# First-product chunks of a dense block inside the entry of a two-layer expert kernel, its outputs in four banks, and the first loads in another order

## What was changed

The eight chunks of block 0's first product (`dense_chunk`) are issued in steps 7, 9, 11, 13, 15, 16, 17 and 18 of the entry, into banks 3 and 4, with their activations on ACT one step later into `hid_first`, a buffer of its own. Dummy products stay in steps 3 to 6 alone. The per-batch weights have a bank each; DVE adds the base to two of them before the entry and to the other six in steps 1 to 3, and takes the sums of absolute values of the generators in steps 4 and 5. The output products (`first_outputs`) go to banks 0 to 3, with the ranks after the second tile. DVE takes all four output tiles in a row (`take_abel`), beside the first polynomial steps, and does what uses them (`use_abel`) before the last polynomial step. The first loads are issued in another order. Blank lines are left out of the diff.

```diff
@@ -303,6 +303,9 @@
         bsT = setup[:, D:2 * D]
         wbaseT = setup[:, 2 * D:4 * D]
         bsw = units[:, 5, :].rearrange("p (b o) -> p b o", b=B)
+        hid_first = units[:, 4:6, :].rearrange("p s n -> p (s n)").rearrange("p (c t) -> p c t", c=2 * HC)
         masks = units[:, 0:2, :].rearrange("p s n -> p (s n)")
@@ -444,6 +447,9 @@
         LOG_ONE = 128.0
         LOG_SLACK = 5 * 12.0 + 1
         EARLY = EXPERTS[0]
+        CHUNK_STEP = (7, 9, 11, 13, 15, 16, 17, 18)
         LOGIT_BANK = (7, 6)
@@ -464,23 +470,28 @@
             sp.dma_start(crep[:, :], cond).then_inc(s_cond, 16)
             sp.dma_start(setup[:, 0:4 * D], lora).then_inc(s_cond, 16)
-            sp.dma_start(A_, gens).then_inc(s_gens, 16)
-            sp.dma_start(row[:, :], rows).then_inc(s_rows, 16)
-
-            def load_x(g):
-
+            def load_x_cols(g):
                 at = slice(g * GROUP, (g + 1) * GROUP)
                 sp.dma_start(x_all_t[:, at, :, :].rearrange("p t k j -> p t (k j)"),
                              x_cols[at, :, :].rearrange("t p n -> p t n")).then_inc(s_xt[g], 16)
+            def load_x_rows(g):
+                at = slice(g * GROUP, (g + 1) * GROUP)
                 sp.dma_start(res[:, at, :], x_rows.rearrange("(t p) d -> p t d", p=P)[:, at, :]).then_inc(s_x[g], 16)
-            load_x(0)
+            load_x_cols(0)
+            sp.dma_start(row[:, :], rows).then_inc(s_rows, 16)
             sp.dma_start(con[:, :], consts).then_inc(s_small, 16)
             sp.dma_start(col[:, :], cols).then_inc(s_small, 16)
-            load_x(1)
+            load_x_rows(0)
+            load_x_cols(1)
+            sp.dma_start(A_, gens).then_inc(s_gens, 16)
             sp.dma_start(AT_, gens_t).then_inc(s_gens_t, 16)
+            load_x_rows(1)
             for g in range(2, NGROUPS):
-                load_x(g)
+                load_x_cols(g)
+                load_x_rows(g)
             for s in range(6):
                 sp.dma_start(units[:, 8 + s, :], units0[s]).then_inc(s_dense0 if s < 2 else s_units0, 16)
@@ -725,6 +736,11 @@
                                              bias=abel_dot[:, t:t + 1]).then_inc(s_sig, 1)
+                    if l == 0 and st.k - 1 in CHUNK_STEP:
+                        c = CHUNK_STEP.index(st.k - 1)
+                        act.wait_ge(y.dh, c + 1)
+                        nc.scalar.activation(hid_first[:, c, :], ps[3 + c % 2][:, :], ACT.Gelu,
+                                             bias=ab1[:, c:c + 1]).then_inc(y.da, 1)
                     g, odd = divmod(st.k - SQUARE_AT - 1, 2)
                     if l == 0 and not odd and 0 <= g < GENS:
                         act.wait_ge(s_prod, g + 1)
@@ -806,9 +822,6 @@
             def dense(l, blocks, after_routed, between=None):
                 y = L[l]
-                if l == 0 and not after_routed:
-                    act.wait_ge(y.norm, NT)
-                    act.wait_ge(s_res, NT)
                 if after_routed:
                     for s in range(2):
                         act.wait_ge(y.ostore[s], 16 * ((TILES[l] + 1 - s) // 2))
@@ -818,15 +831,11 @@
                         if between and c == 4:
                             between(l)
                         act.wait_ge(y.dh, 2 * HC * i + c + 1)
-                        if l == 0 and not after_routed and c == 2 * HC - 1:
-                            act.wait_ge(s_qzero[0], 16)
                         if l == 0:
                             nc.scalar.activation(hid_col[:, c, :], ps[2 + c % 4][:, :], ACT.Gelu,
                                                  bias=ab1[:, c:c + 1]).then_inc(y.da, 1)
                         else:
                             nc.scalar.activation(hid_col[:, c, :], ps[2 + c % 4][:, :], ACT.Silu).then_inc(y.da, 1)
-                        if l == 0 and not after_routed and c >= GENS:
-                            scale(A_, 7, c - GENS)
                 if len(blocks) == 1:
                     one(blocks[0])
@@ -837,7 +846,9 @@
             entry(0)
             scale_squares()
             route_exp(0)
-            dense(0, range(DENSE_BEFORE[0]), False, ranks)
+            for g in range(GENS):
+                scale(A_, 7, g)
+            ranks(0)
             exponentials()
             routed(0)
             dense(0, range(DENSE_BEFORE[0], NBLK), True)
@@ -855,6 +866,10 @@
         def _(dve):
             V = nc.vector
+            def add_base(b):
+                dve.wait_ge(s_weffmm, b + 1)
+                V.tensor_tensor(weff[:, b, :, :].rearrange("p k o -> p (k o)"), ps[b][:, :], wbaseT, ALU.add).then_inc(s_weff, 1)
             def prepare():
                 V.memset(zeros, 0.0).then_inc(s_zero, 1)
                 V.memset(logits[:, :, :], -1e30).then_inc(s_prep, 1)
@@ -867,12 +882,8 @@
                 dve.wait_ge(s_prep, 4)
                 for b in range(B):
                     V.tensor_scalar(bsw[:, b, :], bsT, c2[:, b:b + 1], None, ALU.mult).then_inc(s_bsw, 1)
-                for b in range(B):
-                    dve.wait_ge(s_weffmm, b + 1)
-                    V.tensor_tensor(weff[:, b, :, :].rearrange("p k o -> p (k o)"), ps[b % 4][:, :], wbaseT,
-                                    ALU.add).then_inc(s_weff, 1)
-                    if b in (B // 2 - 1, B - 2):
-                        norms(A_, b // (B // 2), 4, s_gens, 16)
+                for b in range(2):
+                    add_base(b)
                 dve.wait_ge(s_rows, 16)
             def entry(l):
@@ -881,6 +892,11 @@
                 E = EXPERTS[l]
                 def step(st):
+                    if l == 0 and 1 <= st.k < B // 2:
+                        add_base(2 * st.k)
+                        add_base(2 * st.k + 1)
+                    if l == 0 and 4 <= st.k < 6:
+                        norms(A_, st.k - 4, 4, s_gens, 16)
                     if st.has(q + 2):
                         s, t = st.slot(q + 2), st.tile(q + 2)
                         dve.wait_ge(y.pow, t * POW_STEPS[l] + 2)
@@ -918,7 +934,7 @@
                         after(dve, y.norm, st, q, 2)
                         if l == 0:
                             after(dve, s_res, st, q, 2)
-                            stat.then(V.scalar_tensor_tensor(c_row[:, s, :], ps[t % 4][:, 0:D], 1.0, r("b_base"),
+                            stat.then(V.scalar_tensor_tensor(c_row[:, s, :], ps[t % 3][:, 0:D], 1.0, r("b_base"),
                                                              ALU.mult, ALU.add, accum_out=row_sum[:, s:s + 1]))
                             stat.then(V.tensor_scalar(neg_mean[:, s:s + 1], row_sum[:, s:s + 1], -1.0 / D, None, ALU.mult))
                             stat.did(V.scalar_tensor_tensor(g_row[:, s, :], c_row[:, s, :], neg_mean[:, s:s + 1], r("ln_g"),
@@ -1090,11 +1106,13 @@
                 dense_begun(0)
+                dve.wait_ge(s_id2, 16)
+                dve.wait_ge(L[0].do, GROUP)
                 for g in range(GENS):
-                    add_abel(g)
+                    take_abel(g)
                     dve.wait_ge(s_scaled, GENS + g + 1)
-                    dve.wait_ge(s_id2, 16)
                     steps.did(stt(m(PU_, g), m(A_, g), X1 / X2, m(A2_, g)))
+                for g in range(GENS):
                     steps.then(stt(m(V_, g), m(A_, g), X5 / X6, m(A2_, g)))
                     steps.did(stt(m(V_, g), ident2, X4 / X6, m(V_, g)))
                 assert steps.k == POLY_FIRST * GENS
@@ -1112,6 +1130,8 @@
                 for g in range(GENS):
                     low.did(V.tensor_tensor(m(A_, g), m(A_, g), ident2, ALU.add))
                 low.wait()
+                for t in range(GROUP):
+                    use_abel(t)
                 for g in range(GENS):
                     dve.wait_ge(s_prod, 2 * GENS + g + 1)
                     steps.then(stt(m(A_, g), ps[g][:, :], X2 * X6, m(A_, g)))
@@ -1203,12 +1223,17 @@
                 if l == 0:
                     dve.wait_ge(s_res, NT)
-            def add_abel(t):
+            def take_abel(t):
+                y = L[0]
+                dve.wait_ge(y.do, t + 1)
+                bank = ps[t] if t < GROUP else ps[6 + t % 2]
+                V.tensor_tensor(abel[:, t, :], bank[:, 0:D], r("ab2"), ALU.add).then_inc(y.doc, 1)
+            def use_abel(t):
                 y = L[0]
                 dabel = Chain(dve, s_dabel, DABEL_STEPS)
-                dve.wait_ge(y.do, t + 1)
-                V.tensor_tensor(abel[:, t, :], ps[6 + t % 2][:, 0:D], r("ab2"), ALU.add).then_inc(y.doc, 1)
                 dve.wait_ge(y.doc, t + 2)
                 dabel.start(t)
@@ -1226,7 +1251,8 @@
                         if l == 1:
                             add_dense(t)
                             continue
-                        add_abel(t)
+                        take_abel(t)
+                        use_abel(t)
                         if i >= NBLK // 2:
                             for m in range(2 * (t - NT // 2), 2 * (t - NT // 2) + 2):
@@ -1279,7 +1305,7 @@
```

(54 more changed lines are left out.)

## What the kernel has to compute

```python
# conditional projection: a weight of its own for each batch b
c = x @ W_base.T + b_base + 2 * sum_e cond[b, e] * (x @ As[e].T) @ Bs[e].T
xn = layernorm(c) * ln_g + ln_b
abel = gelu(xn @ aw1 + ab1) @ aw2 + ab2            # dense block, 256 -> 1024 -> 256
moe = top-2 of 6 experts(xn), weighted by a softmax  # logits = xn @ gate_w + gate_b
nonabel = moe @ expm(gens[0]) @ expm(gens[1]) @ expm(gens[2]) @ expm(gens[3])
gate = sigmoid(concat(abel, nonabel) @ gc_w + gc_b)
x = x + c + abel * (1 - gate) + nonabel * gate
```

## Where the time went without the edit

| | |
|---|---|
| time, median of 3 runs | 718.37 us (718.32 to 720.04) |
| profiled execution: its time | 714.11 us |
| profiled execution: its span | 712.3 us |
| PE busy | 677.7 us (95%) |
| DVE busy | 337.6 us (47%) |
| ACT busy | 168.5 us (24%) |
| GpSimd (POOL) busy | 177.3 us (25%) |
| PE's share of the chain that ended last | 79% |
| mean DMA rate over the span | 132 GB/s |

### Its profile

How to read it: one execution, slowest core, us unless ns; L and a number is a source line. 1 busy time by engine, 2 the same in 40 slices (tenths; PEclk the granted TensorE clock), 3 DMA queues, 4 the chain that set the end, 5 groups by cost and what they waited for, 6 DMA issues and landing times.

```text
span 712.3 us, 12771 instructions
## 1 busy us (share of the span) xinstructions
PE 677.7 (95%) x3719; PEld 551.6 (77%) x3720; DVE 337.6 (47%) x874; ACT 168.5 (24%) x379; POOL 177.3 (25%) x239
## 2 busy tenths in 40 slices
PE   7989999799999999989989988999999999999997
PEld 6764798699999995557578845578999999997656
DVE  6776783365444444044467656204344344441063
ACT  1445122222222220311316651201111111111120
POOL 0750673050000004750003314750000000001770
PEclk9999999999999999999999999999999999999999
DMA  9999742632222214895020073221222222221361
GB/s 327 395 377 288 236 145 74 220 113 74 74 69 65 73 59 114 260 379 215 0 81 39 2 295 107 100 104 52 74 72 66 68 74 70 69 66 54 108 182 49
DMA packets 60573, 94.14 MB, mean 132 GB/s; under 512 B 9728, under 2 KB 51584, under 8 KB 57216
## 3 DMA queue, kind: packets, MB, share of 16 engines
q1 hardware_dynamic: 54400, 77.00, 31.2%
q0 software_dynamic: 6144, 16.79, 7.4%
HBM read 59.68 MB, written 34.08 MB: 132 GB/s over the span
## 4 chain that ended last, share of the span: by engine, by line
PE 79%; DVE 6%; POOL 4%; issue 3%; DMA 3%; SPq 2%; ACT 2%; DVEq 0%; ACTq 0%; POOLq 0%
PE ps L1464 21%; PE ps L1480 20%; PE ps L1522 11%; PE ps L1510 10%; PE ps L1392 6%; PE ps L1276 5%; POOL queue L638 4%; PE ps L1341 3%; SPq L540 2%; PE ps L1369 2%; DMA units<-in_units 1%; PE ps L1320 1%; DVE small L1045 1%; DVE ring L921 1%; DVE z_all L889 1%
## 5 line engine op out<-in xcount | busy, mean ns | idle before, releaser
L1464 PEld LDWEIGHTS ps<-ring 128*128 128x128 f32 x1312 | 160.4, 193 | 7.6 <-issue 2.0
L1464 PE MATMUL ps<-ring 128*128 128x128 f32 x1312 | 161.4, 277 | 2.9 <-DVE ring L1148 2.8
L1480 PE MATMUL ps<-units,ring 128*128 x656 | 155.4, 380 | 1.1 <-issue 0.6
L1480 PEld LDWEIGHTS ps<-units,ring 128*128 128x128 f32 x656 | 118.3, 190 | 14.9 <-issue 2.1
L1522 PE MATMUL ps<-units,ring 128*128 128x256 f32 x512 | 113.9, 383 | 6.6 <-issue 3.7
L1522 PEld LDWEIGHTS ps<-units,ring 128*128 128x128 f32 x512 | 98.2, 192 | 24.8 <-issue 8.1
L1510 PE MATMUL ps<-znt,units 128*128 (+1 forms) x256 | 111.9, 594 | 2.7 <-DVE units L1133 1.0
L663 POOL DMA_INDIRECT z_all<-answer,pos_i x32 | 31.1, 973 | 305.1 <-DMA answer<-ring 295.9
L1510 PEld LDWEIGHTS ps<-znt,units 128*128 128x128 f32 x256 | 48.1, 190 | 61.1 <-issue 59.8
L1148 DVE COPY ring<-units 128x1024 f32 x82 | 60.5, 739 | 46.3 <-issue 46.1
L638 POOL DMA_INDIRECT queue<-z_all,pos_i x64 | 64.2, 1004 | 58.4 <-DVE table L1038 39.5
(11 more groups left out here) (158 smaller groups left out, 602.3 us busy)
## 6 DMA issues: line engine op xcount, KB each, us to landing
units<-in_units SPq DMA_DIRECT2D x24, 1024.0 KB, 11.0
z_all<-queue SPq DMA_DIRECT2D x82, 128.0 KB, 2.0
answer<-ring SPq DMA_DIRECT2D x82, 128.0 KB, 1.7
queue<-units SPq DMA_DIRECT2D x1, 5760.0 KB, 27.9
queue<-ring SPq DMA_DIRECT2D x1, 4736.0 KB, 32.3
units<-in_x_cols SPq DMA_DIRECT2D x4, 512.0 KB, 9.1
res<-in_x_rows SPq DMA_DIRECT2D x4, 512.0 KB, 9.9
units<-in_w1c SPq DMA_DIRECT2D x4, 512.0 KB, 5.3
```

What stands on the lines that cost most here:

```text
L1464: i = mm(ps[2 + s][:, c * P:(c + 1) * P], q_w1[:, s, k * HID + c * P:k * HID + (c + 1) * P], q_col[:, s, k, :], start=(k == 0), stop=(k == ...
L1480: i = mm(ps[6 + s][:, 0:D], q_hidc[:, s, c, :], flat[:, bass.ds(at + W2_AT + c * D, D)], start=(c == 0), stop=(c == HC - 1))
```

## On the chip

The edit hardly moved the run time (+0.45%).

The changed kernel took 719.97 us (median of 20 runs, 717.16 to 722.48), the kernel before 716.88 us in the 20 runs beside and before them (713.61 to 720.04; its first three gave the 718.37 shown above). The ratio is 1.0045, 95% interval 1.0031 to 1.0060: slower by 3.2 us. The profiled execution of the changed kernel had a span of 717.1 us.

What follows compares the result with a forecast made beforehand. Up to about 107 us TensorE and VectorE were taken to bound the kernel in turn; TensorE's gain would be lost to VectorE's work behind a later queue table, starting the squarings 2.6 us later: 721.2 us, range 716.5 to 725.0.

Steps and rivals of the forecast that it cites:

- The total: Whole kernel: 721.2 us, with the squarings starting near 110 instead of 107.5 (+2.6 us) and nothing behind them changed.
- The entry ends about 8 us later: End of block 0's entry: logits about 8 us late, from about +2 in the first steps and about 6 from the chunks.
- The early steps, +2 us: First entry steps: six weight sums (0.62 us each) and two 1.2 us norms move in; first row 2.5 us sooner; about +2.
- The lower clock: Risk after new idle stretches of TensorE: a lower granted clock would add 1 to 3 us; no chance of its own given.
- The chunks lengthen the entry by about 6 us: Entry from step 6 on: TensorE work of some 38 us where it took 31.5, so it ends about 6 us later.
- Output products end 6 us early: Behind the entry: about 14 us of chunks leave, logits come about 8 us late, so output products finish about 6 us early.
- The table ends at 80.5 us: Queue table behind the entry: its end moves from 73.3 to about 80.5 us, so TensorE's gain does not get through.
- VectorE's run behind the table: Outputs, polynomial additions and scalings, low terms and gate dots follow the table; first last polynomial step ends about 107.5, fourth 109.6.
- The scatters stay off the path: Behind the queue table: scatters end about 8 us later, near 125, still before the exponentials end at about 132.
- The other side: Early steps overlap better, table by 76, outputs by 78, squarings 2.5 us earlier: 716 us; faster by over 0.3% had chance 0.19.

## Review

### Why the prediction was right

**Main cause.** The change moved the first product of dense block 0 off the place behind the entry, and PE (TensorE) finished the block's outputs at 83.7 us instead of 87.5. VectorE gave that back and more. Six base additions and two norms (sums of the generators' absolute values) moved into the steps of the entry in which VectorE set the pace, eight chunks were added to the steps in which PE did, and the queue table ended 9.9 us later (83.2 instead of 73.3 us). All of VectorE's polynomial work and the gate dots (multiplications of the output tiles by the gate's weights) then followed in one serial run of 25.6 us, where before much of it had run under PE's output products. The squarings began 3.2 us later, which is the measured loss. With the six additions alone put back ahead of the entry the stretch from VectorE's first row statistic to the first squaring, 95.1 us in the changed kernel, fell by 5.0 us (0.9981 of the kernel before); with the gate dots alone moved behind the last polynomial steps it fell by 2.8 us (1.0015); with both, and the chunks still in the entry, it fell by 7.7 us and the kernel took 0.9929 of the kernel before, where the changed kernel itself took 1.0040 on the same chip. So the loss comes from where VectorE's work was put, and not from the chunks.

**The total.** Forecast were 2.8 us more, with the squarings 2.6 us later and nothing changed behind them. Measured: 3.2 us by the ratio, 3.2 us at the squarings, 3.2 us at the first routed product. That the last three agree so closely is in part luck: the 16 products that make the per-batch weights took 7.14 us in the profiled execution of the kernel before and 8.83 in that of the changed one, but 7.14 again in two other kernels with the start of the changed one, and from the first row statistic on the difference is 4.1 us. The absolute 721.2 us rested on three runs of before with a median of 718.37; over 20 runs that median is 716.88.

**The entry ends about 8 us later**, 2 us of it in the early steps and 6 us by the chunks. Measured 10.9 us at the last logits, split otherwise: TensorE's first squaring of a generator in the entry, in step 6, came 6.2 us later (33.73 instead of 27.56 us), and from there on the entry was 4.8 us longer.

*The early steps, +2 us.* This is the term that was too small. By the prediction's own numbers six additions at 0.62 us and two norms at 1.2 us, less 2.5 us for the earlier first row, are 3.6 us and not 2. And the first row began only 0.9 us sooner in the profiled execution (15.57 instead of 16.46 us), as the 16 weight products took longer; in another kernel with the same start it came at 13.94 us. From the first row to that squaring the kernel before took 11.1 us, the changed one 18.2 and, with the additions put back ahead of the entry, 13.1; the 2.0 us that are left are about what the two norms last.

*The lower clock*, named as a risk of 1 to 3 us and not put into the sum, did happen. TensorE was idle for 5.09 us until the last of the moved additions was done, and the granted clock was 0.52 of full speed between 20 and 30 us, which is the lower of the two levels (1.2 GHz) nearly throughout. Ten dummy products in that idle stretch brought it to 1.00 and took 1.0 us off the stretch up to the squarings (2.5 us off the time, within 0.3 to 4.8). The Trainium skill, TensorE: Matmul & The Clock Gate, What's actually happening, says that "the default state is throttled, and activity releases the throttle"; the trace agrees, with 0.52 for that stretch without the ten products and 1.00 with them. The kernel before had a shorter drop of its own, to 0.50 between 16 and 18 us.

**The chunks lengthen the entry by about 6 us**, from 31.5 to about 38 us of TensorE work from step 6 on. It took 36.3 us (32.59 to 68.85), so 4.8 us more. TensorE had almost no pause there, as forecast; its pieces were shorter than the sum had them, with chunks and squarings at 1.72 and 1.73 us instead of 1.8 and most transposes at 0.22 us instead of 0.37. Against a kernel with the chunks behind the entry again the changed entry was only 3.3 us longer, because that one ended its entry at a granted clock of 0.84.

**Output products end 6 us early.** 3.8 us: the entry's end came 3 us later than forecast, and the place behind it was shorter by 14.8 us instead of 14.

**The table ends at 80.5 us.** 83.2 us; this error of 2.7 us is the entry's, passed on.

**VectorE's run behind the table takes 27 us up to the end of the first of the last polynomial steps** (80.5 to 107.5). It took 24.1 us (83.20 to 107.32). A scaling or addition of 128x512 in a row of them cost 0.60 to 0.66 us from start to start, not the 0.7 us of one alone, and the gate dots took 3.8 us, not 4.8. The end of that step was forecast at 107.5 and came at 107.3 us: two errors of nearly 3 us cancelled there. That the total came out nearer than its terms were is luck. The prediction set this against 105.3 us before, but that is the end of the third of the four steps; the first ended near 103.9. It did no harm, as the squarings were forecast from the last.

**The scatters stay off the path.** They began at 83.5 and the last at 124.6 us, 10 us later than before; the last product ahead of the routed experts ended near 133. Agreed. Just behind, the chain of the changed kernel does run over two reads of the queue (4.38 us from 134.44 and 4.80 us from 142.75), where that of the kernel before runs over TensorE; but TensorE was 3.2 us behind at the start of the routed experts (134.74 instead of 131.53) and again at 150.45 instead of 147.23 us, so these waits cost nothing that lasted.

**The other side.** The case for a faster kernel (table by 76, outputs by 78, squarings 2.5 us earlier, 716 us) did not come about in the changed kernel. With the additions alone ahead of the entry the table came at 78.4, the outputs at 78.9 and the squarings at 105.9 us, 1.6 us earlier than before, and the kernel took 0.9981 of the kernel before (0.9956 to 1.0005): the same direction, with less. The kernel with both parts moved had its table at 78.9 and its outputs at 79.4 us, the squarings at 103.7, and took 710.33 us: beside the earlier table it had the gate dots behind the last polynomial steps, worth 2.8 us, which the prediction did not consider.

What stays open: the two norms in steps 4 and 5 (1.21 us each) were not moved by themselves; what made the weight products take 7.14 us in some executions and 8.83 to 9.46 in others is not known; and the span of the profiled execution grew by 4.8 us where the squarings moved by 3.2. The remaining 1.6 us lie behind the routed experts of layer 0, whose following product started 3.3 us later (286.1 instead of 282.8 us), in a part of the program that is the same; executions of one kernel differ by more than that.

### What to carry to other kernels

When work of one engine is moved into a phase, add up every engine's work in that phase, step by step: the busy share of the phase (VectorE 30 of 44 us here) hides that single steps have no slack. Work that fits into a gap, like the six additions here under the products that feed them, costs almost nothing there, and its full length a few steps later. And when a shortened stage is followed by a serial chain of another engine, look for what that chain can put off: 3.8 us of gate dots that no one was waiting for were worth 2.8 us here.

### What the runs showed of the hardware

A VectorE operation with both inputs in SBUF (the on-chip memory) took longer while GpSimd ran an addition of its own there. The normalisation of a tile (L905, 128x256) took 0.88 us from 20.07 us, with GpSimd's addition of 128x256 running from 19.95 to 20.67 us; the same operation took 0.48 us in the kernel before at 20.00 us, with no such addition between 19.33 and 21.13 us. In the entries of both kernels there are 64 such operations of VectorE (L905 and L940, L889 and L924 before). The 19 that overlap a GpSimd addition took 0.52 to 0.95 us, the 45 others 0.47 to 0.49 us. Over the 16 tiles its mean is 630 ns in the changed kernel and 522 ns before, while the operation next to it (L940, L924 before) fell from 617 to 520 ns: the collisions moved from one to the other and did not grow (11 before, 8 now). The Trainium skill, GPSIMD Engine Reference, Specifications, names the SBUF interfaces as shared with VectorE, with contention for instructions "with two SBUF inputs"; the trace agrees.

Interleaving the activations of the chunks with the squares of the entry cost ScalarE one table load inside the entry (1.28 us at 41.65 us) and none when the two functions then alternated. The next loads came at 73.00 us, for the routing's exponential, and at 133.81 us, for the routed experts' activations; the kernel before had a single load behind the one at its start up to there, at 63.34 us, and its exponential needed none. The load at 73.00 us delayed the ranks by 0.1 us at most: TensorE had them at 76.79 us, and ScalarE was free for them at 76.87.
